# Four-lane transformer kernel: steps of the linear attention in the first five layers moved by one or two rounds

**Profiler page.** One profiled execution on the slowest core, in us unless ns is written; L12 is line 12 of the kernel. 1 busy time (PEld: TensorE's weight loads), 2 busy tenths in 40 slices (PEclk: granted clock), 3 DMA queues, 4 the chain that ended last, 5 costly groups with the idle time before them and its releaser, 6 DMA issues.

```text
span 3608.2 us, 76159 instructions
## 1 busy us (share of the span) xinstructions
PE 2934.0 (81%) x32152; PEld 2343.0 (65%) x32152; DVE 2246.6 (62%) x5862; ACT 1838.1 (51%) x4118; POOL 493.0 (14%) x639
## 2 busy tenths in 40 slices
PE   5788888778888848877888588997888899787895
PEld 3566666456666638766777476885767688675574
DVE  4655555565555558988888766347666634764427
ACT  3555555455555547777777244334444433444232
POOL 1210000211000122222222102010010201002000
PEclk8899898888998969889899699997999999798897
DMA  2000000000000010000000100001010000101000
GB/s 91 1 1 1 1 1 1 1 1 1 1 1 1 1 50 7 7 8 9 7 4 1 59 3 25 1 1 48 3 48 3 19 7 2 48 3 48 0 1 24
DMA packets 16997, 48.97 MB, mean 14 GB/s; under 512 B 1168, under 2 KB 9616, under 8 KB 14096
## 3 DMA queue, kind: packets, MB, share of 16 engines
q1 hardware_dynamic: 16656, 44.10, 3.5%
HBM read 41.99 MB, written 2.10 MB: 12 GB/s over the span
## 4 chain that ended last, share of the span: by engine, by line
PE 53%; DVE 32%; ACT 11%; issue 3%; POOL 1%; DMA 0%; SPq 0%; DVEq 0%; POOLq 0%; ACTq 0%
PE ps L333 6%; DVE LN L2019 5%; PE ps L324 5%; PE ps L1897 3%; PE ps L1359 3%; PE ps L390 3%; PE ps L477 3%; DVE M L493 2%; PE ps L298 2%; DVE RS L239 2%; DVE LN L2032 2%; PE ps L1370 2%; ACT LN L270 2%; PE ps L1841 2%; ACT LN L306 1%
## 5 line engine op out<-in xcount | busy, mean ns | idle before, releaser
L306 ACT COPY LN<-ps 128x512 f32<-128x512 f32 (+5 forms) x592 | 302.5, 547 | 443.9 <-PE ps L799 106.1
L285 POOL TENSOR_TENSOR RS<-RS,MISC 128x4 f32<-128x4 f32 x184 | 186.0, 1011 | 1583.3 <-DVE RS L251 1583.2
L493 DVE TENSOR_REDUCE M<-ps 128x6 f32<-128x768 f32 x256 | 241.5, 955 | 132.1 <-PE ps L477 93.8
L298 PE MATMUL ps<-cons,LN 128*128 128x128 f32 x672 | 128.2, 329 | 188.0 <-ACT LN L270 103.5
L298 PEld LDWEIGHTS ps<-cons,LN 128*128 128x128 f32 x672 | 91.2, 166 | 230.7 <-ACT LN L270 94.3
L2019 DVE TENSOR_TENSOR LN<-LN 128x1024 f32<-128x1024 f32 (+2 forms) x192 | 220.3, 1147 | 27.8 <-ACT LN L306 16.8
L390 PE MATMUL ps<-LN 32*128 32x256 f32 x1024 | 187.8, 441 | 54.4 <-DVE LN L529 31.8
L638 DVE TENSOR_REDUCE M<-ps 128x12 f32<-128x1536 f32 x64 | 112.4, 1756 | 167.9 <-PE ps L380 167.8
L324 PE MATMUL ps<-LN,wAB 128*128 128x512 f32 x384 | 201.5, 656 | 15.8 <-ACT LN L343 8.9
L1897 PE MATMUL ps<-LN,wAB 128*128 128x128 f32 x1024 | 151.1, 310 | 74.3 <-ACT LN L306 73.7
L393 PE MATMUL ps<-LN 32*128 32x256 f32 x1024 | 202.4, 474 | 4.3 <-DVE M L493 4.3
(11 more groups left out here) (363 smaller groups left out, 7493.4 us busy)
## 6 DMA issues: line engine op xcount, KB each, us to landing
LN<-frame SPq DMA_DIRECT2D x16, 1024.0 KB, 4.9
wAB<-wb SPq DMA_DIRECT2D x16, 256.0 KB, 2.6
LN<-frame SPq DMA_DIRECT2D x8, 512.0 KB, 3.5
LN<-wd SPq DMA_DIRECT2D x8, 512.0 KB, 7.0
wAB<-wa SPq DMA_DIRECT2D x1, 3840.0 KB, 16.6
wCs<-wc SPq DMA_DIRECT2D x1, 2336.0 KB, 10.6
XA<-xin SPq DMA_DIRECT2D x8, 256.0 KB, 7.8
y<-XA SPq DMA_DIRECT2D x8, 256.0 KB, 2.3
```

The source lines that it names most:

```text
L285: pool.e.tensor_tensor(c.r[:, 40:44], c.r[:, 36:40], mhalf, ALU.pow).then_inc(*c.G.inc((k, "rstd")))
L298: ins = pe.e.transpose(ps[:, n * 128:(n + 1) * 128], src[:, n, :], ident)
L306: act.e.copy(dst, ps).then_inc(*c.A.inc(named(k, done)))
L493: return dve.e.tensor_reduce(cols[:, 2 - 2 * h:4 - 2 * h, :, q.at], src, X_AX, ALU.max, negate=True)
```

**Old kernel.**

- median of 3 runs: 3613.58 us (3605.19 to 3625.88)
- profiled execution, its own time: 3610.3 us
- its span, first to last instruction: 3608.2 us
- PE busy: 2934.0 us, 81%
- DVE busy: 2246.6 us, 62%
- ACT busy: 1838.1 us, 51%
- POOL busy: 493.0 us, 14%
- mean granted TensorE clock: 0.893

**Task.**

```python
for i in range(4):
    x = x + self_attention(layer_norm(x, ln1_g[i], ln1_b[i]), Wq[i], Wk[i], Wv[i], Wo[i], bo[i])
    h = layer_norm(x, ln2_g[i], ln2_b[i])
    x = x + (gelu(h @ W1[i] + b1[i]) @ W2[i] + b2[i])
# self_attention: heads 0..3 local softmax attention in windows of 128,
# heads 4..7 causal linear attention in buckets of 64:
q = softmax(q, axis=-1); k = elu(k) + 1
ctx = cumsum(einsum('bhund,bhune->bhude', k, v), axis=2)
ctx = ctx / (cumsum(k.sum(axis=-2), axis=-2)[..., None] + 1e-6)
out = einsum('bhund,bhude->bhune', q, ctx shifted by one bucket)
```

**Patch.** In each of the 32 l1 layers (8 groups, 4 layers):

- PE: ctx0 goes from step 7 to step 8 (ahead of ctx1), qg from 7 to 9 (ahead of the local values), lin from 10 to 11 (behind the second transposes).
- DVE: `dve_linear_in` goes from 5 to 6, behind `dve_minus_max`; `dve_linear_soft` from 6 to 7; `dve_linear_ctx` from 9 to 10, behind `dve_local_out`. The bias bo is added to Z at step 3 and b2 at step 15, each behind a wait for the norm that reads Z, no longer after the products.
- ACT: the two exponentials of the linear attention go from 5 to 6, the copies of ctx0, qg and lin from 7, 7 and 10 to 8, 9 and 11.

In all 80 norms that ACT applies, DVE writes the negated mean after the variance, and POOL forms the shift with one product where it had two. No engine gets another operation otherwise, and no matmul, copy or DMA is added or dropped. (An unused RMS form of the norm is dropped from the source.)

```diff
         def dve_stats(dve, c, k, src):
+            mean = c.r[:, 24:32].rearrange("p (i c) -> p i c", c=2)[:, :, 0]
+            dve.e.tensor_scalar(c.r[:, 48:52], mean, -1.0, None, ALU.mult).then_inc(*c.D.inc((k, "-mean")))
...
         def pool_norm_shift(pool, c, k):
+            pool.wait_ge(c.D, (k, "-mean"))
             pool.wait_ge(c.G, (k, "rstd"))
-            pool.e.tensor_tensor(c.r[:, 44:48], c.r[:, 40:44], mean, ALU.mult).then_inc(*c.G.inc())
-            pool.wait_ge(c.G)
-            pool.e.tensor_tensor(c.r[:, 44:48], c.r[:, 44:48], mone, ALU.mult).then_inc(*c.G.inc((k, "shift")))
+            pool.e.tensor_tensor(c.r[:, 44:48], c.r[:, 40:44], c.r[:, 48:52], ALU.mult).then_inc(*c.G.inc((k, "shift")))
...
         def pe_l1(pe, c, g, i):
             pe_max_tr(pe, c, k)
             yield
-            (qg: bank 0, wait qsoft, four transposes)
+            pe_by_key(pe, c, k, v, 0)
+            yield
             (ctx0)
-            pe_by_key(pe, c, k, v, 0)
-            yield
             (ctx1)
             pe_by_key(pe, c, k, v, 1)
             yield
+            (qg: bank 0, wait qsoft, four transposes)
             pe_local_values(pe, c, k, v)
             yield
+            pe.wait_ge(c.A, (k, "os"))
+            pe_tr4(pe, c, k, OS1, 1, c.D, "on")
+            yield
+            pe.wait_ge(c.D, (k, "on"))
+            pe_tr4(pe, c, k, ON1, 1, c.A, "onT")
             (lin: bank 0, wait cn, six products)
-            pe.wait_ge(c.A, (k, "os"))
-            pe_tr4(pe, c, k, OS1, 1, c.D, "on")
-            yield
-            pe.wait_ge(c.D, (k, "on"))
-            pe_tr4(pe, c, k, ON1, 1, c.A, "onT")
             yield
...
         def dve_l1(dve, c, g, i):
+            dve.wait_ge(c.A, (k, "normed", 3))
+            dve.e.tensor_tensor(Z, Z, rep4(wv("bo")[:, i * 128:(i + 1) * 128]), ALU.add).then_inc(*c.D.inc((k, "bo")))
             yield
             dve_maxima(dve, c, k, 0)
             yield
+            dve_maxima(dve, c, k, 1)
+            yield
+            dve_minus_max(dve, c, k, v)
             dve_linear_in(dve, c, k, v)
-            dve_maxima(dve, c, k, 1)
-            yield
-            dve_minus_max(dve, c, k, v)
+            yield
             dve_linear_soft(dve, c, k, v)
             yield
             yield
             yield
+            dve_local_out(dve, c, k)
             dve_linear_ctx(dve, c, k, v)
-            yield
-            dve_local_out(dve, c, k)
```

More of the change, by code:

```diff
@@ L231, in ended, with dve_norm @@
                 s.mark(key)
-        def dve_norm(dve, c, k, src, dst, rms=False, eps=1e-5):
+        def dve_norm(dve, c, k, src, dst):
             r = c.r
@@ L245, in dve_norm @@
             dve.wait_ge(c.D)
[L246 to L252, removed]
+            dve.e.tensor_scalar(r[:, 36:40], mv[:, :, 1], 1e-5, None, ALU.add).then_inc(*c.D.inc((k, "var")))
             yield
@@ L256, in dve_norm, with dve_stats @@
                 rs = r[:, 40 + i:41 + i]
[L257 to L261, removed]
+                ins = dve.e.tensor_scalar(dst[:, i, :], src[:, i, :], r[:, 24 + 2 * i:25 + 2 * i], rs,
+                                          ALU.subtract, ALU.mult)
                 ins.then_inc(*c.D.inc((k, "normed", i)))
-        def dve_stats(dve, c, k, src, rms=False, eps=1e-5):
-            next(dve_norm(dve, c, k, src, src, rms, eps))
+        def dve_stats(dve, c, k, src):
+            next(dve_norm(dve, c, k, src, src))
+            mean = c.r[:, 24:32].rearrange("p (i c) -> p i c", c=2)[:, :, 0]
+            dve.e.tensor_scalar(c.r[:, 48:52], mean, -1.0, None, ALU.mult).then_inc(*c.D.inc((k, "-mean")))
         def act_norm(act, c, k, src, dst):
@@ L273, in pool_norm_shift @@
         def pool_norm_shift(pool, c, k):
-            mean = c.r[:, 24:32].rearrange("p (i c) -> p i c", c=2)[:, :, 0]
             yield from pool_norm(pool, c, k, False)
+            pool.wait_ge(c.D, (k, "-mean"))
             pool.wait_ge(c.G, (k, "rstd"))
-            pool.e.tensor_tensor(c.r[:, 44:48], c.r[:, 40:44], mean, ALU.mult).then_inc(*c.G.inc())
-            pool.wait_ge(c.G)
-            pool.e.tensor_tensor(c.r[:, 44:48], c.r[:, 44:48], mone, ALU.mult).then_inc(*c.G.inc((k, "shift")))
+            pool.e.tensor_tensor(c.r[:, 44:48], c.r[:, 40:44], c.r[:, 48:52], ALU.mult).then_inc(*c.G.inc((k, "shift")))
             yield
@@ L791, in pe_l1 @@
             yield
+            ps = c.bank(pe, 0, c.A, (k, "qg"))
+            pe.wait_ge(c.D, (k, "qsoft"))
+            for j in range(4):
+                ins = pe.e.transpose(ps[0:64, j * 128:(j + 1) * 128], VQ[:, j, 68:132], ident)
+            ins.then_inc(*c.P.inc((k, "qg_pe")))
             pe_local_values(pe, c, k, v)
             yield
+            pe.wait_ge(c.A, (k, "os"))
[3 more added lines that the diff above has]
+            pe_tr4(pe, c, k, ON1, 1, c.A, "onT")
             ps = c.bank(pe, 0, c.A, (k, "lin"))
@@ L936, in dve_l1 @@
             yield
-            dve_linear_in(dve, c, k, v)
             dve_maxima(dve, c, k, 1)
@@ L940, in dve_l1 @@
             dve_minus_max(dve, c, k, v)
+            dve_linear_in(dve, c, k, v)
+            yield
             dve_linear_soft(dve, c, k, v)
@@ L951, in dve_l1 @@
             dve.wait_ge(c.P, (k, "z_pe"))
+            dve.wait_ge(c.D, (k, "bo"))
             dve.e.tensor_tensor(Z, Z, v4(c.ps[0]), ALU.add).then_inc(*c.D.inc((k, "z")))
-            dve.wait_ge(c.D)
-            dve.e.tensor_tensor(Z, Z, rep4(wv("bo")[:, i * 128:(i + 1) * 128]), ALU.add).then_inc(*c.D.inc())
             k = (g, i, "ln2")
@@ L962, in dve_l1 @@
             yield
+            k = (g, i, "mlp")
+            dve.wait_ge(c.A, ((g, i, "ln2"), "normed", 3))
+            dve.e.tensor_tensor(Z, Z, rep4(wv("b2")[:, i * 128:(i + 1) * 128]), ALU.add).then_inc(*c.D.inc((k, "b2")))
             yield
             yield
-            k = (g, i, "mlp")
             dve.wait_ge(c.P, (k, "sum"))
+            dve.wait_ge(c.D, (k, "b2"))
             dve.e.tensor_tensor(Z, Z, v4(c.ps[0]), ALU.add).then_inc(*c.D.inc((k, "y")))
-            dve.wait_ge(c.D)
-            dve.e.tensor_tensor(Z, Z, rep4(wv("b2")[:, i * 128:(i + 1) * 128]), ALU.add).then_inc(*c.D.inc())
             if i == 3:
@@ L1036, in act_l1 @@
             yield
+            act_weights(act, c, k, v, 0)
             yield
-            act_copy(act, c, k, v["QG"], c.ps[0][0:64, :], "qg_pe", "qg")
             act_copy(act, c, k, CTX[:, :, 0:3:2, :],
                      c.ps[1][0:64, 0:260].rearrange("p (b u c) -> p b u c", b=2, c=65), "ctx0_pe", "ctx0")
-            act_weights(act, c, k, v, 0)
-            yield
             act_copy(act, c, k, CTX[:, :, 1, :], c.ps[0][0:64, 0:130].rearrange("p (b c) -> p b c", c=65),
@@ L1046, in act_l1 @@
             yield
+            act_copy(act, c, k, v["QG"], c.ps[0][0:64, :], "qg_pe", "qg")
             act_copy(act, c, k, OS1, v4(c.ps[1]), "values", "os")
             yield
+            yield
+            act_copy(act, c, k, v["XT"], c.ps[1][:, :], "onT_tr", "onT")
             act_copy(act, c, k, v["LT"][:, :, 64:256],
                      c.ps[0][:, :].rearrange("p (b c) -> p b c", b=2)[:, :, 64:256], "lin_pe", "lin")
-            yield
-            act_copy(act, c, k, v["XT"], c.ps[1][:, :], "onT_tr", "onT")
             yield
```

**After the run.** New time over old: 0.977, so faster.

The changed kernel takes **3526.3 us** (median of 4 runs, 3525.6 to 3543.5), the kernel before 3617.1 beside it (median of 4, 3605.2 to 3625.9): ratio **0.977, 95% interval 0.974 to 0.979**. The forecast was 3561 us, with a range of 3512 to 3622. Faster was right and the range held, but the gain is 91 us by the medians (84 by the two profiled spans) where 52 were forecast. The time lies outside the forecast's own 3530 to 3595; it is the price (3525) of one of the rivals, "the clock mostly holds", which had a chance of 0.20.

A forecast was written before the change was run, and what follows sets the result against it. PE sets the pace, losing 19.6 us to waits and 14.5 to the clock per 128.35 us period. Savings of 47 (l1), 4 (norms) and 1 (biases) take 3610.3 to 3558, plus 3.3 for the median: 3561 us, range 3512 to 3622.

The forecast's parts named there:

- the clock mostly holds: Rival for l1 periods: clock loss only 6 us with the waits as worked out, 3525 us; chance 0.20.
- Round 3: Lane 0 at step 3, lane 2 at 11: new wait of second transposes for the copy of k, 2.5 us.
- Rounds 10 and 11: Worst waits: 1.9 us before second transposes, 1.7 before lin, 2.4 before the next lane's transposes; together 6.0.
- So the waits mostly change their place: PE's waits per l1 period: 17.6 us forecast against 19.6 now.
- I take 10, nearer to the middle: Clock loss per l1 period: 10 us taken, between bounds of 14.5 as now and 6.
- belong together: PE's two losses per period, 19.6 us of waits and 14.5 of clock: the clock is low behind long waits.
- the first rival: The waits move and the clock stays: loss 14.5, period 128.4, time 3607 to 3614 us; chance 0.20.
- lin's 8.3 us: lin's waits per l1 period for a bank whose reader is another lane's DVE work: 8.3 us, forecast gone.
- in full rounds a spare round hides it: Biases ahead of products: 0.69 us leaves the product-to-norm chain, counted 0 except last rounds, 1 us.
- The norms: 4 us forecast: One shift product instead of two saves 0.27 us a norm; some 14 PE waits in l0 stretches: 4 us.
- ACT's order binds: Rival: uncovered table loads in rounds 2, 3, 10 and 15 add 5.1 us a period, 3638 us; chance 0.13.
- the cover that I named: ACT busy 71 of 128 us, so 16 more table loads, 20.5 us, add nothing more to the sum.

The follow-up runs named there:

- Experiment 4: Kernel before, with ten unused identity products filling PE's wait ahead of lin in lanes 2 and 3: 3595.8 us, 0.996.
- after: The changed kernel itself, run beside the kernel before: 3526.3 us, 0.977.
- experiment 1: Changed kernel with lin back at its old step 10 (ctx and copy of lin one round earlier): 3521.1 us, 0.975.
- 7: Changed kernel with ctx0 back at step 7 and DVE's and ACT's linear_in, soft and exponentials at old steps; qg stays late: 3567.7 us, 0.986.
- 5: Changed kernel with linear_in, soft and the exponentials back at their old steps on DVE and ACT; PE's moves stay: 3539.2 us, 0.979.
- experiment 8: Changed kernel with both biases added behind the products again: 3538.6 us, 0.979.
- experiment 9: Changed kernel with the norm's shift made by two products on POOL again, no negated mean on DVE: 3547.5 us, 0.980.
- experiment 3: Kernel before with only the early biases and one-product shift, no linear attention step moved: 3599.4 us, 0.997.
- experiments 10 to 12: Changed kernel with linear attention's exponentials just ahead of the weights on ACT; 10 and 12 (same kernel) also lin back: 3507.9, 3512.0 us; 11: 3501.6 us.

**Why the prediction was right, and where it was off.**

**The waits: right, nearly round by round.** Forecast 17.6 us, measured 15.6 in the period shown and 14.4 to 16.1 in the six. Round 3: 2.5 forecast for the second transposes; measured 1.18 for q, behind local_out, and 1.33 for them, behind the copy of k. Round 4: 0.7 + 0.8, and 0.32 + 0.77. Round 5: 1.5, and 1.59. Round 7: 1.1 for lin; it is q that waits, 1.65. Rounds 10 and 11: 1.9 + 1.7 + 2.4, and 1.76 + 1.73 + 0.76; the last was too long, since I set 2.5 us of lin and scores at the full clock against it, and at 0.58 to 0.60 they take 3.8 (389.46 to 393.30). Round 13: 1.0, and 1.29. Rounds 14 to 0: 3.0, and 1.10 + 0.59 + 0.35 + 0.43. Round 6's 0.7 was not found. "So the waits mostly change their place" holds.

**The clock: the term that was mis-sized.** "I take 10, nearer to the middle" between 14.5 and 6; it is 3.0 in the period shown, 3.8 over the six and never above 5.7, so below my lower bound. In the prediction's terms the waits fell by 4.1 us a period where 2.0 were forecast, the clock's cost by 8.7 where 4.5 were. That bound was made as if PE stayed slow as often as before, and only its cost were hidden in the waits that follow. What happens is that it falls less often. Before, the period of the earlier trace rows has the two falls of the earlier trace rows and three more, the longest behind another wait of lin (windows of the kernel before):

```profile
371.00:375.00 4.00, 3.87 (x80) 3.38 (x80) 3.89 (x14) 2.53 (x8) 1.40 (x3) 0.58 0.02 4
378.00:390.00 12.00, 10.12 (x65) 7.87 (x66) 3.84 (x9) 2.88 (x4) 0.00 (x0) 0.57 0.00 0
...
450.00:454.00 4.00, 4.00 (x15) 2.60 (x14) 0.76 (x2) 1.71 (x3) 0.00 (x0) 0.57 0.02 4
```

After, the period shown has one, behind the pair of waits of round 11; so have three more of the six, and the other two have three falls each. Experiment 4 shows the link (waits filled, 0.90 to 0.94), the table its size. Where I wrote that the two "belong together" and then took the clock from the middle between two bounds, I had the mechanism and not the size.

The Trainium skill, TensorE: Matmul & The Clock Gate, "A second HAM failure mode", named beside the first rival, would have frequent short idling make the clock swing. This trace agrees only in part: after still has 17 waits in the period shown, 0.2 to 1.8 us each, and a clock of 0.97.

**What the sum was multiplied by.** I worked from a period of 128.35 us, the longest; the three of full 1 together have 378.7, 126.2 each. The gain of an average full period is 12.9, not the 15.5 of the one I modelled and not the forecast 6.4. For the mixed stretches I counted half: 1.4 x 3.2 = 4.5 us; measured 1.2 + 4.1 = 5.3. That the rival "the clock mostly holds" gave 3525 is partly luck: it had 10.5 us in 8 periods, the trace has 12.9 in 6, and 14 in mixed 1, l0 and mixed 2. That the range held is owed to its having taken in this rival.

**lin and qg.** I put lin's 8.3 us first. Beside the rest of the change its move is worth nothing on the whole (experiment 1), though it takes its waits away. qg's leaving step 7, with 2.3 us of waits a period, is worth about 22, and ctx0's, which I had given no term at all, about 28: of the 23 us by which the profiled spans of 7 and 5 differ, 13 are in the mixed stretches and 10 in the full ones. How ctx0 does it in the mixed stretches is open; I followed no chain there.

**Biases: 1 us forecast, 12 measured by the medians (not clear of noise).** I reasoned that "in full rounds a spare round hides it". It does not: with the biases late, the wait of the second transposes for local_out is 2.5 us where after has 1.8, and that of the up products for the gain and bias (L952) 1.8 where it has 1.1. Both stand behind an addition and its statistics on DVE, and each is longer by 0.73, about the 0.69 of a bias. That is the second case of experiment 8's expectation, two norms a period. The sum of the waits is no larger (14.9 and 15.4), since the clock costs 6.4 in place of 3.8 and a slower PE waits less elsewhere; 12.4 of the 13.4 us by which the profiled spans differ stand in the full stretches.

**The norms: 4 us forecast.** PE's waits for the norm over the whole span are 103.5 us before (38 times), 90.6 after (32) and 93.5 with two products (experiment 9):

```profile
PE ps L289 <- ACT LN L263: 90.6, 32, 10.7
```

```profile
PE ps L289 <- ACT LN L261: 93.5, 32, 10.9
```

Taking back the shift alone gives 2.9 us of these waits again. ACT's norms are 96 and not the 80 that I counted (DVE has 96 instructions more after, POOL 96 fewer), and DVE's negated mean takes 0.16 us each, 16 in all, under the 21 that I had allowed. In the l0 stretch alone the wait for the norm fell from 25.1 to 17.1, nearly as much as the stretch became shorter (8.4). With the biases or the shift taken back alone it is 15.6 and 17.8; with these two and no step moved (experiment 3) it is 21.3. So about half of that fall goes with the biases and the shift together, and the rest with the moved steps; by what chain was not followed.

**Table loads: 14 a period, as counted** (7 at L334, 4 at L654, 3 at L1027), and nothing shows that they cost more than their 1.28 us: in the rows of after above, a copy ends at 423.03, the load starts at 423.04, and its activation starts at 424.42. The rule cited with the prediction (the Trainium skill, ScalarE: Activation LUTs, "What ACT_TABLE_LOAD costs") has a drain of 1.38 us besides; these rows show none. "ACT's order binds" did not come: the loads rose and the waits fell. But the cover that I named is thin, as experiments 10 to 12 show: 14 loads fewer in 345 us, and 1.7 us less of waits a period. Whether the loads or the exponentials' new place in ACT's order give this was not separated. That gain, 25 us, stands mostly outside the full stretches (6.3 and 4.1 in the mixed ones, 3.0 and 2.5 in the full ones, most of the rest after the last q, 4.5 of it behind l1, in code that is the same).

**The stages after l1** did not move beyond noise, as forecast: from the last sum of l1 to the end 2325.5 us before and 2330.0 after. The profiled executions of the experiments have 2325.5 to 2333.5 there, with the same code: so far can two executions differ in work that nobody changed.

**What to carry to other kernels.**

When PE sets the pace and its clock moves, price a wait twice: for itself, and for the work at the lower clock behind it. Here a change that took 4 us of waits out of a period gave 13. A step whose wait vanishes in one mixture of lanes can cost as much in another, so do the sum for each mixture. And take more than one period: six of the same order differed by up to 4 us here. Whether short waits hold the clock better than long ones with the same sum is not shown.

**What was not expected of the hardware.**

The clock can fall in one period and not in another behind the same work and nearly the same waits. Experiment 9 has after's order on PE; here is the same part of a round in both, four us ahead and the four us in question, first of after (waits 1.10, 0.59 and 0.35 us from 417.98 to 422.86), then of experiment 9 (1.03, 0.59 and 0.35, from 416.87 to 421.75):

```profile
420.00:424.00 4.00, 3.06 (x23) 2.46 (x22) 3.93 (x7) 3.30 (x6) 0.00 (x0) 1.00 0.00 0
424.00:428.00 4.00, 3.57 (x24) 2.31 (x22) 1.86 (x5) 3.51 (x6) 0.00 (x0) 1.00 0.02 4
```

```profile
419.00:423.00 4.00, 3.06 (x22) 2.35 (x21) 3.93 (x8) 3.73 (x7) 0.00 (x0) 0.98 0.00 0
423.00:427.00 4.00, 4.00 (x14) 2.36 (x13) 1.75 (x5) 3.50 (x6) 0.00 (x0) 0.59 0.01 4
```

3.06 of 4 us busy in both, and then 1.00 against 0.59. The next period of after itself, in the same execution (waits 1.09, 0.59 and 0.35, from 531.41 to 536.30), goes as experiment 9 does:

```profile
533.00:537.00 4.00, 3.06 (x23) 2.39 (x22) 3.90 (x7) 3.30 (x7) 0.00 (x0) 1.00 0.00 0
537.00:541.00 4.00, 4.00 (x12) 1.93 (x10) 2.30 (x6) 3.50 (x6) 0.00 (x0) 0.57 0.01 4
```

In experiment 9, the period with this stretch took 116.3 us (waits 13.2) where the one before it took 112.7 (waits 13.5). So a period's clock cost is good to a few us only, and differences of 10 us between two medians, as of the biases and the shift, carry some of this in them.
